# Context tiles amid the scan's taps, some of its sums on other engines, and keys stored by channel halves

## The chip, the cores and the metric

One core of a Trainium2 chip. Its engines run side by side and meet at semaphores only: TensorE (PE in the profile; PEld are its weight loads), VectorE (DVE), ScalarE (ACT), GpSimd (POOL) and SyncE (SP), whose queue issues all DMAs here. The metric is the device time of one execution in microseconds (us).

## The reference

Six residual blocks over x (2 batches of 256 rows, 256 channels) and a context of 4096 rows per batch:

```
x = x + cross_attention_masked(layernorm(x), ctx, ctx, mask)       # 16 heads of 16 channels
x = x + state_scan(layernorm(x))                                   # per channel: 16 states, 256 steps
x = x + mixture_of_experts_top2(layernorm(x))                      # 8 experts, 256 to 256
x = x + cross_attention(layernorm(ctx), layernorm(layernorm(x)))   # 16 heads of 64 channels
x = x + windowed_self_attention(layernorm(x))                      # 16 heads in 4 groups
x = x + mixture_of_experts_top1(layernorm(x))                      # 8 experts, gelu between two layers
```

The scan gates its input, xg = x * sigmoid(x Wg + bg), then per channel d runs s = s A[d] + xg[t] B[d], y[t] = s C[d] + D[d] xg[t]; y + xg goes through a norm with gamma and beta.

## The kernel before, in words

The order of the work is written out by hand, as one instruction list per engine; each wait is an explicit semaphore count. Sums are in fp32, except that the first attention's scores are products of keys and queries split in three bf16 parts.

*Key stage of the first attention (once per batch, lines 1053 to 1076 on TensorE).* The context, transposed, lies in RX. 16 units (i, e) each project 512 keys on 128 channels: two products into one of four PSUM banks. For each unit ScalarE writes the high bf16 part (L766), VectorE the rest (L1603), ScalarE the middle part (L771) and GpSimd the low part (L641). The parts of a unit pair lie in one of four places, and SP stores them to `key_parts` in HBM (L489, 768 KB each). Even units hold channels 0 to 127 (heads 0 to 7), odd ones 128 to 255, so either half is complete only at the end. When all stores have landed, SP loads the keys and queries of head 0 (`head_in`, L497), mask pieces 4 and 5, head 1, and so on. VectorE turns the integer mask pieces into bf16 (`mask_taken`, L1584) between units. TensorE goes on with 16 value tiles (`values`, L1067); behind tile 7 and each later one stands one of the 8 steps of `maximum_scores` for head 0 (L1078), for which VectorE keeps running maxima (L1625). After the last one VectorE splits the maxima in three parts (L1635 to L1644), TensorE turns them (L1092) and the heads begin. During the 16 heads of a batch GpSimd computes vectors and matrix powers that the scan needs (L658 to L673).

*Scan (lines 1170 to 1208 on TensorE, 1667 to 1770 on VectorE).* Steps are cut into 8 blocks of 32. The first gated half (channel half m) is written by VectorE at L1670. `k_terms` and its sum (L1683, L1687) give the 33 tap weights; ScalarE makes a diagonal per tap (L842, a ring of 16 places), and TensorE adds 33 tap products per half into one PSUM bank each (`YP`, L1188). VectorE meanwhile makes `in_terms` (a product of 7 x 16 x 32 = 3584 elements per partition) and sums it, for each of 4 pairs of half and batch (L360, L1697); then the states from block to block (L1715 to L1725); then `out_terms` and its sum for each pair (L366, L1739), added to `YP` at L1744.

*Context tiles.* The context norm for the later cross attention goes in 16 tiles of 512 rows: SP loads one, ScalarE normalizes it (4 operations, L858), TensorE turns it (8 transposes, L1198), ScalarE evicts it with gain and shift (2 operations, L851), SP stores it. This comes behind the last tap on both engines. Behind it TensorE turns y (L1207), ScalarE copies it (L875), and VectorE does the norm (`ln_dve(2)`), gamma, beta and the residual (L1765 to L1769), and the next norm.

*Norms.* `ln_dve` is statistics (L1547), their aggregation (L1550), ScalarE's root (L740), a reciprocal (L1553) and one operation per tile (L1556); `ln_pe` turns the result (L1018). TensorE idles meanwhile.

Of the kernel before, what the change touches and what calls it, by code (L numbers as in the profile page):

```python
# [32 lines left out]
FIRST_MAX_AT = 7  # L33
PIECE_AT = {4: 0, 6: 1, 14: 2}
PIECE_ASKED = {2: 2, 3: 3}
TURNED_PIECES = {1: 4, 3: 5, 5: 6, 7: 7}
# [33 lines left out]
K_READY = 2  # L70
POWERS = 5
# [7 lines left out]
def program(nc, a, out):  # L79

    with ExitStack() as ctx:
# [33 lines left out]
        def banks(name):  # L115
# [16 lines left out]
        qryS = RK[:, 4096:4608].bitcast(BF16).rearrange("p (u k) -> p u k", u=KEY_SLOTS)  # L132
        expS = [PT[:, i, :] for i in range(4)] + [RK[:, 4608 + 512 * i:5120 + 512 * i] for i in range(4)]
# [4 lines left out]
        parts = [v.bitcast(BF16).rearrange("p (m g k) -> p m g k", m=DC, g=3)  # L138
                 for v in (RK[:, 4096:7168], OA[:, 0:12, :].rearrange("p h k -> p (h k)"))]

        def part(i, e, g):
            return parts[i % 2][:, e % 2, g, e // 2 * 512:e // 2 * 512 + 512]
# [91 lines left out]
        kp_d = [[sem(f"keys_dram_{s_}_{e}") for e in range(2)] for s_ in range(2)]  # L234
# [8 lines left out]
        conv, y_turn, y_norm, scan_done = sem("conv"), sem("y_turn"), sem("y_norm"), sem("scan_done")  # L243
        y_done = sem("y_done")
# [99 lines left out]
        terms = [v.rearrange("p (c a n) -> p c a n", c=NBK - 1, a=TAU) for v in flat]  # L344

# [75 lines left out]
        def _(sp):  # L421
# [25 lines left out]
            for b in range(B):  # L447
# [36 lines left out]
                for i in range(NPK // 4):  # L484
                    for m in range(DC):
                        if i * DC + m in PIECE_ASKED:
                            mask_piece(PIECE_ASKED[i * DC + m])
                        sp.wait_ge(kp_l, b * NPK + i * 4 + DC + m + 1 + 2)
                        sp.dma_start(key_parts[bass.ds(b, 1), m, :, :, bass.ds(i * 1024, 1024)]  # L489
                                     .rearrange("b g p k -> p (b g) k"), parts[i % 2][:, m, :, :]).then_inc(kp_d[i % 2][m], 16)  # L490
                if b == 0:
                    sp.wait_ge(qa_d, 32)
                for m in range(DC):
                    for s_ in range(2):
                        sp.wait_ge(kp_d[s_][m], 16 * (2 * b + 2))

                def head_in(h, u):  # L497

                    row = (h % 8) * 16
                    half = h // 8  # L500
                    for n, (lo, hi) in enumerate(((0, 3), (0, 2), (0, 1))):
                        p0, p1 = (0, 48, 80)[n], (48, 80, 96)[n]
                        sp.dma_start(keyS[p0:p1, u, :],
                                     key_parts[bass.ds(b, 1), bass.ds(half, 1), lo:hi, bass.ds(row, 16), :]
                                     .rearrange("a m g p k -> p (a m g) k")).then_inc(ks_in[u], 16)
                        sp.dma_start(qryS[p0:p1, u, :],
                                     qry_parts[bass.ds(half, 1), n:n + 1, bass.ds(row, 16), bass.ds(b * S, S)]
                                     .rearrange("m g p k -> p (m g) k").broadcast_to([16, hi, S])).then_inc(ks_in[u], 16)

                head_in(0, 0)  # L510
# [5 lines left out]
                for h in range(2, KEY_SLOTS):  # L516
                    head_in(h, h)
# [5 lines left out]
                with sp.Fori(1, H // KEY_SLOTS) as p:  # L523
                    for u in range(KEY_SLOTS):
                        sp.wait_ge(a_scored, (b * H + KEY_SLOTS * p + u - KEY_SLOTS + 1) * EXP_STEPS)
                        head_in(KEY_SLOTS * p + u, u)
# [27 lines left out]
            sp.wait_ge(tile_ag, B * 8 * 4)  # L554
            for u in range(4):
                tile_load(u, u, tile_in)
# [61 lines left out]
        def _(pool):  # L618
# [86 lines left out]
            def bank_c(u, n):  # L705
                return scoreC[:, u, 2 * n:2 * n + 2, :].rearrange("p k q -> p (k q)")
# [303 lines left out]
        def _(pe):  # L1010
# [192 lines left out]
            for t in range(NT4):  # L1203
                if t >= 2:
                    pe.wait_ge(y_norm, t - 1)
# [838 lines left out]
```

## Time and profile before

| | us |
|---|---|
| three runs | 2073.53, 2068.78, 2073.84 (median 2073.53) |
| profiled execution, its own time | 2069.27 |
| its span, first to last instruction | 2067.2 |
| TensorE busy | 1931.6 (93%) |
| VectorE busy | 1402.9 (68%) |
| ScalarE busy | 1276.8 (62%) |
| GpSimd busy | 1164.0 (56%) |

The stages by their start, in us: keys of batch 0 at 19.4, its heads at 90.6, keys of batch 1 at 321.9, its heads at 398.4, scan at 643, first experts at 766, cross attention at 799, self attention at 1909, last experts at 2001.
### The profile page before, as it was taken

Reading aid. Unit: us, or ns where it says so; the run is one execution under the profiler, and the core shown is the slowest. Engines: PE = TensorE matmul, PEld = TensorE weight load, DVE = VectorE, ACT = ScalarE, POOL = GpSimd, SP = SyncE. Lnnn points to the kernel's source line nnn. Section 1 sums busy time; section 2 is a strip of 40 time slices with the busy share of each in tenths; the row PEclk is TensorE's granted clock in tenths of the full one; section 3 lists DMA queues with packets and bytes.
Section 4 is the critical chain, followed back from the end, with each engine's and each line's share of the span. In section 5 each row is a group of like instructions: output and inputs, shape, how many; then the busy total and the mean of one; then the engine's idle time right before and its main releaser. Section 6 shows DMA issues by size and latency. Waiting matters only on the chain.

```text
span 2067.2 us, 40984 instructions
## 1 busy us (share of the span) xinstructions
PE 1931.6 (93%) x14216; PEld 1246.2 (60%) x14280; DVE 1402.9 (68%) x1951; ACT 1276.8 (62%) x2016; POOL 1164.0 (56%) x1139
## 2 busy tenths in 40 slices
PE   7899999799997759999999999999999999996988
PEld 3555555555553544676667766686677666774556
DVE  4677774588875964777777777756777767774433
ACT  4377775377774842676776767746766667672221
POOL 5778886778882000475665757554757566575000
PEclk9999999999998759999999999999999999998989
DMA  8632335754412551000000000200000000001100
GB/s 314 177 66 53 62 98 192 204 107 89 98 28 93 175 199 41 9 9 0 8 8 8 8 0 8 89 9 1 8 8 8 0 8 8 8 0 58 56 1 11
DMA packets 57314, 120.03 MB, mean 58 GB/s; under 512 B 7659, under 2 KB 35838, under 8 KB 51455
## 3 DMA queue, kind: packets, MB, share of 16 engines
q1 hardware_dynamic: 57218, 118.79, 20.0%
q8 instruction: 56, 0.92, 0.2%
q14 instruction: 40, 0.33, 0.1%
HBM read 96.48 MB, written 22.28 MB: 57 GB/s over the span
## 4 chain that ended last, share of the span: by engine, by line
PE 85%; DVE 5%; ACT 3%; issue 3%; DMA 1%; POOL 0%; ACTq 0%; SPq 0%; DVEq 0%; POOLq 0%
PE proj_bank L1237 24%; PE turn_bank L1326 12%; PE score_bank L1313 8%; PE proj_bank L1126 6%; PE score_bank L1086 5%; PE proj_bank L1313 4%; PE turn_bank L1111 4%; PE turn_bank L1106 2%; PE proj_bank L1111 2%; PE score_bank L1188 2%; PE score_bank L1354 1%; PE proj_bank L1106 1%; PE turn_bank L1073 1%; PE turn_bank L1526 1%; ACT RX L851 1%
## 5 line engine op out<-in xcount | busy, mean ns | idle before, releaser
L717 POOL TENSOR_TENSOR RV<-RV,RS 128x512 f32<-128x512 f32 x480 | 613.1, 1277 | 67.0 <-ACT RS L898 29.9
L1880 DVE TENSOR_TENSOR RS<-RS,turn_bank 128x1024 f32<-128x1024 f32 (+1 forms) x288 | 314.1, 1156 | 56.1 <-PE turn_bank L1257 56.1
L717 POOL TENSOR_TENSOR RV<-RS 128x512 f32<-128x512 f32 x32 | 41.1, 1284 | 511.1 <-ACT RS L898 511.1
L898 ACT ACTIVATE RS<-RS 128x1024 f32<-128x1024 f32 (+1 forms) x288 | 288.8, 1003 | 5.2 <-DVE RS L1880 4.4
L1326 PE MATMUL turn_bank<-RS,RV 128*64 128x256 f32 x2176 | 257.4, 385 | 7.0 <-DVE OA L1869 7.0
L939 ACT ACTIVATE RS<-score_bank 128x1024 f32<-128x1024 f32 x192 | 179.4, 952 | 102.4 <-DVE WA L1857 52.0
L1237 PE MATMUL proj_bank<-RK,RX 128*128 128x128 f32 x2048 | 240.7, 276 | 1.1 <-issue 1.1
L1237 PEld LDWEIGHTS proj_bank<-RK,RX 128*128 128x128 f32 x2048 | 236.1, 192 | 9.0 <-issue 7.3
L1237 PE MATMUL proj_bank<-RX,RK 128*64 128x512 f32 x1024 | 230.3, 592 | 2.0 <-ACT RK L886 1.2
L658 POOL TENSOR_TENSOR RK<-RK 128x256 f32<-128x256 f32 (+3 forms) x309 | 190.8, 617 | 55.5 <-POOL RK L658 37.1
L1855 DVE TENSOR_TENSOR WA<-score_bank,WA 128x1024 f32<-128x1024 f32 (+1 forms) x160 | 178.9, 1118 | 63.0 <-PE score_bank L1313 57.5
L1326 PEld LDWEIGHTS turn_bank<-RS,RV 128*64 128x64 f32 x2176 | 149.1, 137 | 103.8 <-issue 39.5
L1625 DVE CUSTOM_DVE_ANT_0 OA<-score_bank,RS 128x1024 bf16<-128x1024 f32 x128 | 155.5, 1215 | 61.9 <-PE score_bank L1086 61.9
L1625 DVE CUSTOM_DVE_ANT_0 RK<-score_bank,RS 128x1024 bf16<-128x1024 f32 x128 | 155.7, 1216 | 51.4 <-PE score_bank L1086 49.0
L1313 PE MATMUL score_bank<-QR,RK 64*128 64x256 f32 x1408 | 181.7, 388 | 0.5 <-DVE X L416 0.5
L1086 PE MATMUL score_bank<-RS,RK 96*128 96x512 bf16 x512 | 154.8, 383 | 11.7 <-issue 6.5
L1855 DVE TENSOR_TENSOR WA<-proj_bank,WA 128x1024 f32<-128x1024 f32 x96 | 117.6, 1225 | 60.1 <-PE proj_bank L1313 57.1
L1313 PEld LDWEIGHTS score_bank<-QR,RK 64*128 64x128 f32 x1408 | 131.9, 188 | 30.9 <-issue 14.8
L1237 PEld LDWEIGHTS proj_bank<-RX,RK 128*64 128x64 f32 x1024 | 73.5, 137 | 119.9 <-issue 93.2
L939 ACT ACTIVATE RS<-proj_bank 128x1024 f32<-128x1024 f32 x96 | 98.5, 1026 | 74.0 <-DVE WA L1855 74.0
L1111 PE MATMUL turn_bank<-RK,RS 128*128 128x256 bf16 x704 | 135.7, 275 | 7.9 <-issue 4.8
L801 ACT ACTIVATE RK<-turn_bank 128x512 f32<-128x512 f32 x192 | 111.7, 599 | 36.6 <-PE turn_bank L1111 36.4
(288 smaller groups left out, 3217.5 us busy)
## 6 DMA issues: line engine op xcount, KB each, us to landing
RX<-ctx_dram SPq DMA_DIRECT2D x32, 512.0 KB, 5.1
RS<-key_parts SPq DMA_DIRECT2D x32, 384.0 KB, 4.8
RX<-ctxT_dram SPq DMA_DIRECT2D x8, 1024.0 KB, 9.8
RS<-mask_dram SPq DMA_DIRECT2D x8, 1024.0 KB, 7.0
RS<-key_parts SPq DMA_DIRECT2D x32, 256.0 KB, 4.8
RS<-maskT_dram SPq DMA_DIRECT2D x8, 1024.0 KB, 6.0
context_normed<-RX SPq DMA_DIRECT2D x16, 512.0 KB, 3.8
RX<-context_normed SPq DMA_DIRECT2D x16, 512.0 KB, 7.1
```

Source lines behind the costliest of these rows:

```text
L658: tap(lambda: pool.tensor_tensor(dst, lo, hi, ALU.add))
L717: pool.tensor_tensor(acc[:, u, :], bank_c(u, 0) if n == 1 else acc[:, u, :], bank_c(u, n), ALU.add)\
L898: act.activation(e, e, ACT.Exp).then_inc(c_exp, 1)
L939: act.activation(x, score_banks(n).rearrange("p j (i q) -> p j i q", q=S), ACT.Copy).then_inc(c_kept, 1)
L1086: mm = pe.matmul([WIDE0, WIDE1][i % 2][:, k * 512:(k + 1) * 512], qryS[0:96, u, t * P:(t + 1) * P], keyS[0:96, u, c * 1024 + k * 512:c * 1 ...
L1111: mm = pe.matmul(bank[:, k * S:(k + 1) * S], keyS[:, u, (2 * n + k) * P:(2 * n + k + 1) * P], qryS[:, u, :], start=False, stop=True, skip_ ...
L1237: mm = pe.matmul(PJ[n % 2][rows_[0]:rows_[1], o[0]:o[1]], l, r, start=st, stop=sp_, skip_group_check=rows_[1] - rows_[0] < P)
L1313: mm = pe.matmul(score_banks(s_)[:, j, i * S:(i + 1) * S], keyC[64 * j:64 * j + 64, u, n * P:(n + 1) * P], (QD if u == j else QX)[64 * j:6 ...
L1326: mm = pe.matmul(OPC[64 * j:64 * j + 64, 0:S], valC[:, k, 64 * u:64 * u + 64], scoreC[:, u, k, :], start=k < 2, stop=k >= NKC - 2, skip_gr ...
L1625: dve.tensor_tensor_reduce(unread[i % 2], [WIDE0, WIDE1][i % 2][:, :], maskb[:, t, c * 1024:(c + 1) * 1024], 1.0, NEG, ALU.add, ALU.max, m ...
L1855: ins = dve.tensor_tensor(run, bank, run, ALU.max)
L1880: dve.tensor_tensor(x, x, TP[0][:, S:2 * S].unsqueeze(1).broadcast_to(list(x.shape)), ALU.add)\
```

## The change

Keys: unit j now takes channel half j // 8 and key block j % 8, so the half of heads 0 to 7 comes first; stores go by unit pairs; head 0 is loaded behind store 5, the queries of heads 0 to 3 behind stores 1 to 4; the score steps for the maxima start behind value tile 4.

Scan: four of 16 context tiles come ahead of the taps (two of them ahead of the norm's transposes), five amid the 66 taps, seven behind them. GpSimd makes the first of four input products and sums it by halving; VectorE makes three. TensorE adds up batch 0's output products by 16 products with the identity per half. GpSimd adds beta to X; VectorE centres with gamma first and applies the reciprocal in one operation together with the residual.

Norms: `at_work` issues products with the identity into an unused bank, behind semaphores of the norm's steps, at four norms.

```
-FIRST_MAX_AT = 7
-PIECE_AT = {4: 0, 6: 1, 14: 2}
+FIRST_MAX_AT = 4
+PIECE_AT = {4: 0, 6: 1, 13: 2, 15: 3}
 PIECE_ASKED = {2: 2, 3: 3}
...
+TILE_EVERY = 12
+TILES_FIRST = 4
+TILES = B * 8
...
+        terms_of = [v.rearrange("p (k n) -> p k n", n=NST) for v in flat]
...
         @block.sync
+                for q in range(NPQ):
+                    if q in PIECE_ASKED:
+                        mask_piece(PIECE_ASKED[q])
+                    sp.wait_ge(kp_l, b * NPK + 2 * q + 2 + 2)
+                    sp.dma_start(key_parts[bass.ds(b, 1), q // 4, :, :, bass.ds(q % 4 * 1024, 1024)]
+                                 .rearrange("b g p k -> p (b g) k"), parts[q % PLACES]).then_inc(kp_d[q % PLACES], 16)
+                    if b == 0 and q == 1:
+                        sp.wait_ge(qa_d, 32)
+                    if 1 <= q <= KEY_SLOTS:
+                        queries_in(q - 1, q - 1)
+                    if q == 5:
+                        for k in range(PLACES):
+                            sp.wait_ge(kp_d[k], 16 * (2 * b + 1))
+                    if 5 <= q <= 6:
+                        keys_in(q - 5, q - 5)
                 mask_piece(4)
                 mask_piece(5)
-                head_in(1, 1)
+                keys_in(2, 2)
...
+            sp.wait_ge(tile_ag, TILES * 4)
+            for u in range(4):
+                tile_load(u, u, tile_in)
             sp.wait_ge(pa_x, QT * B)
...
         @block.gpsimd
+            pool.wait_ge(gated, 1)
+            pool.wait_ge(turned_weights, 1)
+            t_ = terms_in[0]
+            in_terms(pool, t_, 0, 0).then_inc(p_terms, 1)
+            for n, w in enumerate((16, 8, 4, 2, 1)):
+                pool.wait_ge(p_terms, n + 1)
+                dst = t_[..., 0:w] if w > 1 else ST[:, 0, :, 0, :].unsqueeze(3)
+                pool.tensor_tensor(dst, t_[..., 0:w], t_[..., w:2 * w], ALU.add).then_inc(p_terms, 1)
+            pool.wait_ge(gate_w_in, 48)
+            pool.wait_ge(ln_norm, NT4 * 2)
+            for t in range(NT4):
+                pool.tensor_tensor(X[:, t, :], X[:, t, :], beta_r, ALU.add).then_inc(x_shifted, 1)
...
         @block.scalar
+                for k in range(PLACES):
+                    act.wait_ge(kp_d[k], 16 * (2 * b + 2))
                 maxima_rows(0, 0)
...
+            act.wait_ge(tile_shift, 1)
+            tile_normed(0, 0)
+            tile_normed(1, 1)
             ln_sqrt(1)
+            tile_turned(0, 0)
+            tile_turned(1, 1)
             ln_evac(1)
+            tile_normed(2, 2)
...
+            tile_normed(3, 3)
+            tile_turned(2, 0)
             act.wait_ge(conv, K_READY)
             for j in range(DC * (TAU + 1)):
...
+                if j % TILE_EVERY == TILE_EVERY - 1:
+                    e = TILES_FIRST + j // TILE_EVERY
+                    tile_normed(e, e % 4)
+                    tile_turned(e - 1, (e - 1) % 2)
+            for e in range(TILES_FIRST + DC * (TAU + 1) // TILE_EVERY, TILES):
+                tile_normed(e, e % 4)
+                tile_turned(e - 1, (e - 1) % 2)
+            tile_turned(TILES - 1, 1)
+            for m in range(DC):
+                act.wait_ge(y_summed, m + 1)
+                act.activation(Y[:, m, 0, :], YP[m][:, 0:S], ACT.Copy).then_inc(y_first, 1)
...
         @block.tensor
+            def at_work(sem_, count, n):
+                pe.wait_ge(sem_, count)
+                for _ in range(n):
+                    pe.matmul(S0[:, 0:P], ident[:, :], ident[:, :], start=True, stop=True)
+            def through_statistics(k):
+                at_work(ln_stat, NT4 * k + 1, 4)
+                at_work(ln_aggr, NT4 * k + NT4, 3)
+                at_work(ln_rstd, k + 1, 4)
...
+            turn_tile(0)
+            turn_tile(1)
             pe.wait_ge(pa_x, QT * B)
+            pe.wait_ge(tile_out, 2 + 4)
             ln_pe(1, 1)
...
+            for m in range(DC):
+                pe.wait_ge(conv, STATES_READY + m + 1)
+                for n in range(NST):
+                    mm = pe.matmul(YP[m][:, TAU:S], ident[:, :], terms_of[m][:, :, n], start=False, stop=(n == NST - 1),
+                                   skip_group_check=True)
+                mm.then_inc(y_summed, 1)
...
+            at_work(ln_stat, NT4 * 2 + NT4, 3)
+            at_work(ln_norm, NT4 * 2 + 1, 6)
+            at_work(scan_done, 1, 6)
+            through_statistics(3)
+            pe.wait_ge(tile_out, TILES * 2 + 4)
             ln_pe(3, 2)
...
+            through_statistics(6)
             ln_pe(6, 4)
...
+            through_statistics(7)
             ln_pe(7, 5)
...
         @block.vector
+            first, second = scan(in_terms(dve, terms_in[1], 0, 1)), scan(in_terms(dve, terms_in[2], 1, 0))
+            n_ = in_sum(1, first)
+            dve.wait_ge(conv, n_)
+            third = scan(in_terms(dve, terms_in[1], 1, 1))
+            in_sum(2, second)
+            dve.wait_ge(conv, third)
+            n_ = scan(dve.tensor_reduce(ST[:, 1, :, 1, :], terms_in[1], AX.X, ALU.add))
+            dve.wait_ge(p_terms, 6)
...
+            made = [scan(out_terms(dve, terms[i], i % DC, i // DC)) for i in range(3)]
+            dve.wait_ge(conv, made[2])
+            summed = [scan(dve.tensor_reduce(y_sums[:, 0, :, :], terms[2], AX.X, ALU.add))]
+            dve.wait_ge(y_summed, 1)
+            made.append(scan(out_terms(dve, terms[0], 1, 1)))
+            dve.wait_ge(conv, made[3])
+            summed.append(scan(dve.tensor_reduce(y_sums[:, 1, :, :], terms[0], AX.X, ALU.add)))
+            for m in range(DC):
+                dve.wait_ge(conv, summed[m])
+                dve.wait_ge(y_first, m + 1)
+                dve.tensor_tensor(blocks(Y[:, m, 1, :], 1, NBK), blocks(YP[m][:, S:2 * S], 1, NBK), y_sums[:, m, :, :],
+                                  ALU.add).then_inc(y_done, 1)
...
+            for t in range(NT4):
+                dve.wait_ge(ln_aggr, NT4 * 2 + t + 1)
+                dve.scalar_tensor_tensor(out=XN[:, t, :], in0=YT[:, t, :], scalar=mv[:, t, 0:1], in1=gamma_r,
+                                         op0=ALU.subtract, op1=ALU.mult).then_inc(ln_norm, 1)
...
             for t in range(NT4):
                 dve.wait_ge(ln_norm, NT4 * 2 + t + 1)
+                dve.wait_ge(x_shifted, t + 1)
+                dve.scalar_tensor_tensor(out=X[:, t, :], in0=XN[:, t, :], scalar=rstd[:, t:t + 1], in1=X[:, t, :],
+                                         op0=ALU.mult, op1=ALU.add).then_inc(scan_done, 1)
```

## Rows read from the trace of the kernel before

**Rows 1.** Timeline, TensorE at the score steps: start, duration, operation, [idle before, releaser].

```profile
66.05 0.61 PE L1086 MATMUL score_bank<-RS,RK 96*128 96x512 bf16 x2 [4.56 <-DMA RK<-query_parts]
...
89.83 0.29 PE L1095 MATMUL score_bank<-QR 128*32 128x128 bf16 x2 [4.19 <-DVE QR L1644]
...
374.23 1.01 PE L1086 MATMUL score_bank<-RS,RK 96*128 96x512 bf16 x2 [6.51 <-issue]
...
397.63 0.29 PE L1095 MATMUL score_bank<-QR 128*32 128x128 bf16 x2 [3.95 <-DVE QR L1644]
```

**Rows 2.** Timeline, SP's queue: the first load of keys in batch 1.

```profile
366.58 0.62 SPq L503 DMA_DIRECT2D RS<-key_parts  x1
```

**Rows 3.** Groups by line, VectorE, scan: shapes, count | busy us, mean ns.

```profile
L360 DVE TENSOR_TENSOR RS<-RK,RS 128x3584 f32<-128x3584 f32 x4 | 15.4, 3883 | 0.0
...
L1715 DVE TENSOR_TENSOR RS<-RS 128x512 f32<-128x512 f32 x12 | 11.8, 1024 | 0.0
```

**Rows 4.** Timeline, VectorE: second gating product, tap terms' sum, states, end of states.

```profile
656.34 0.69 DVE L1670 TENSOR_TENSOR RK<-OA,RV 128x512 f32<-128x512 f32 x1 [1.18 <-ACT RV L834]
...
658.33 1.22 DVE L1687 TENSOR_REDUCE RS<-RS 128x64 f32<-128x1024 f32 x1
...
689.96 1.98 DVE L1715 TENSOR_TENSOR RS<-RS 128x512 f32<-128x512 f32 x2
...
709.85 0.36 DVE L1730 COPY RK<-score_bank 128x64 f32<-128x64 f32 x2
```

**Rows 5.** Timeline: TensorE's taps of one half; ScalarE's tiles 14 and 15.

```profile
660.04 16.08 PE L1188 MATMUL score_bank<-RK 128*128 128x512 f32 x66 [1.82 <-ACT RK L842]
...
734.43 2.14 ACT L858 ACTIVATE RX<-RX,RS 128x256 f32<-128x256 f32 x4
...
737.72 2.14 ACT L858 ACTIVATE RX<-RX,RS 128x256 f32<-128x256 f32 x4
```

**Rows 6.** Timeline: last addition to y, last addition to X, next transposes.

```profile
741.51 0.39 DVE L1744 TENSOR_TENSOR RK<-score_bank,RS 128x224 f32<-128x224 f32 x1
...
753.77 0.42 DVE L1769 TENSOR_TENSOR X<-X,OA 128x256 f32<-128x256 f32 x1
...
757.90 1.97 PE L1018 MATMUL turn_bank<-ident,OA 128*128 128x128 f32 x8 [12.80 <-DVE OA L1556]
```

**Rows 7.** Windows: length, busy (count) PE, PEld, DVE, ACT, POOL; clock, DMA, GB/s.

```profile
692.90:742.80 49.90, 28.42 (x128) 22.80 (x127) 48.94 (x47) 49.14 (x88) 0.00 (x0) 0.55 0.82 279
742.80:771.70 28.90, 15.34 (x48) 10.83 (x49) 15.04 (x58) 5.94 (x11) 0.00 (x0) 0.53 0.52 185
...
1988.00:2005.00 17.00, 11.81 (x38) 9.01 (x38) 5.14 (x21) 2.68 (x4) 0.00 (x0) 0.51 0.00 0
```

**Rows 8.** Timeline, TensorE: first products of the two expert stages.

```profile
766.45 5.42 PE L1223 MATMUL turn_bank<-RV,OA 128*128 128x512 f32 x8
771.71 3.60 PE L1223 MATMUL proj_bank<-RV,OA 128*128 128x512 f32 x8
...
2001.19 5.86 PE L1526 MATMUL turn_bank<-OA,RV 128*128 128x512 f32 x8
```

**Rows 9.** Groups by line, GpSimd: shapes, count | busy us, mean ns.

```profile
L673 POOL TENSOR_TENSOR RK<-RS 128x1024 f32<-128x1024 f32 x40 | 112.7, 2818 | 7.1 <-POOL QR L658 2.9 <-POOL WA L658 2.9 <-POOL RS L658 1.1
L658 POOL TENSOR_TENSOR RK<-RK 128x256 f32<-128x256 f32 x103 | 75.3, 731 | 18.4 <-POOL RK L665 11.2 <-POOL RK L658 7.1
...
L665 POOL TENSOR_TENSOR RK<-QR 128x512 f32<-128x512 f32 x32 | 40.8, 1275 | 2.9 <-POOL QR L658 2.7 <-POOL RS L658 0.2
```

**Rows 10.** Timeline, GpSimd and VectorE at two splits of the maxima.

```profile
88.49 1.26 POOL L665 TENSOR_TENSOR RK<-QR 128x512 f32<-128x512 f32 x1
88.59 1.19 DVE L1644 TENSOR_TENSOR QR<-nm,QR 128x2 bf16<-128x2 f32 x1
...
131.76 0.17 DVE L1644 TENSOR_TENSOR QR<-nm,QR 128x2 bf16<-128x2 f32 x1
```

**Rows 11.** One line of VectorE: duration ns min/median/max, first and last start, form.

```profile
L1860 DVE TENSOR_TENSOR RK<-WA x32: 691/692/694, 836.2 to 1864.8; 128x512 f32<-128x512 f32 x32
```

More of the change, by code:

```diff
@@ L483, in _, with queries_in, keys_in @@
                              .rearrange("b p h n -> p b h n")).then_inc(scan_in, 16)
[L484 to L500, printed above, removed]
+                def queries_in(h, u):
+                    for n, (lo, hi) in enumerate(((0, 3), (0, 2), (0, 1))):
+                        p0, p1 = (0, 48, 80)[n], (48, 80, 96)[n]
+                        sp.dma_start(qryS[p0:p1, u, :],
+                                     qry_parts[bass.ds(h // 8, 1), n:n + 1, bass.ds(h % 8 * 16, 16), bass.ds(b * S, S)]
+                                     .rearrange("m g p k -> p (m g) k").broadcast_to([16, hi, S])).then_inc(ks_in[u], 16)
+                def keys_in(h, u):
                     for n, (lo, hi) in enumerate(((0, 3), (0, 2), (0, 1))):
@@ L810, in exps @@
                         maxima_rows(h + 1, (u + 1) % KEY_SLOTS)
+                for k in range(PLACES):
+                    act.wait_ge(kp_d[k], 16 * (2 * b + 2))
                 maxima_rows(0, 0)
@@ L1172, in _ @@
             pe.wait_ge(gate_w_in, 48)
+            pe.wait_ge(tile_out, 4 + 4)
             for m in range(DC):
@@ L1728, in _ @@
             dve.wait_ge(tap_mm, DC * (TAU + 1))
+            assert count[0] == STATES_READY
             for m in range(DC):
-                dve.tensor_copy(Y[:, m, :, 0:TAU], YP[m][:, :].rearrange("p (b k) -> p b k", b=B)[:, :, 0:TAU])\
-                    .then_inc(y_done, 1)
-            made, summed = [], []
-            def out_sum(i):
-                bb, m = divmod(i, DC)
-                dve.wait_ge(conv, made[i])
-                if i >= 2:
-                    dve.wait_ge(y_done, DC + i - 1)
-                summed.append(scan(dve.tensor_reduce(y_sums[:, i % 2, :, :], terms[i % 3], AX.X, ALU.add)))
@@ L1741, in out_added @@
-            def out_added(i):
-                bb, m = divmod(i, DC)
-                dve.wait_ge(conv, summed[i])
-                dve.tensor_tensor(blocks(Y[:, m, bb, :], 1, NBK), blocks(YP[m][:, bb * S:(bb + 1) * S], 1, NBK),
-                                  y_sums[:, i % 2, :, :], ALU.add).then_inc(y_done, 1)
-            for i in range(B * DC):
-                bb, m = divmod(i, DC)
-                if i >= 3:
-                    dve.wait_ge(conv, summed[i - 3])
-                made.append(scan(out_terms(dve, terms[i % 3], m, bb)))
-                if i:
-                    out_sum(i - 1)
-                if i > 1:
-                    out_added(i - 2)
```

167 lines of the change are left out of this document (78 added, 89 removed).

## The prediction, made before the change was run

> **What bounds the kernel now.** I read the page first (TensorE busy 93% of a span of 2067.2 us), then the chain of waits, then the stages in which TensorE waits or its clock is low. It is the bound nearly everywhere; the change touches the places where it is not.
>
> *Key stages.* TensorE projects 16 value tiles, and the first score step for the row maxima stands behind the eighth. In batch 0 it waits 4.56 us there for the first head's DMAs, and later 4.19 us for VectorE's last maximum; in batch 1 the two waits are 6.51 and 3.95 us [rows 1]. Behind the longer wait the same two score products take 1.01 us instead of 0.61, at the lower clock. The load they wait for was issued at 366.58 us in batch 1, behind all eight stores of the keys [rows 2].
>
> *Scan.* From 659.5 us on VectorE is never idle: 4 input products of 3.88 us and as many sums, 20 us of states, 4 output products and 4 sums [rows 3, 4]. Beside it ScalarE makes the tap diagonals and then normalizes the 16 context tiles, at 3.29 us each [rows 5]. Both chains end near 742 us, and TensorE, which stood idle for 12.8 us, gets the next norm's data at 757.9 [rows 6].
>
> *The restart of TensorE.* Around the norms at 742.8 to 771.7 and 1988 to 2005 us the mean granted clock is 0.53 and 0.51, so nearly all of it is 1.2 GHz, behind idle stretches [rows 7]. The first 8 instructions of the expert products take 5.42 us there and the next 8 take 3.60 [rows 8].
>
> The profiled execution took 2069.27 us, and the sum starts from that. The runs' median is 2073.53, 4.3 above it, so I add 2 at the end.
>
> **Keys by channel halves: -24 us.** The same 32 products, but the half with heads 0 to 7 is complete after 8 of 16 units. SP now issues the queries behind stores 1 to 4 (12 small DMAs of some 0.6 us of queue each; the stores come 3.5 us apart, so they fit between), and the first head's keys behind store 5, once stores 0 to 3 have landed; before, they stood behind store 7. Taking some 5 us from issue to landing (the page's median is 4.8), they are there at about 52 us in batch 0 and 359 in batch 1. The score steps move from the eighth value tile to the fifth, which ends at 55.9 and 361.9. So the first wait goes (4.56 and 6.51). The second goes too (4.19 and 3.95): four value tiles, 4 x 1.73 us, now stand behind the last step and cover its maximum, a mask piece and five small operations, some 5 us. Late next is the mask for the turned scores, issued behind store 7: VectorE meets it one step after the start and may stall some 4 us, inside the same cover. The four waits are 19.2 us; the restarts at the low clock behind them give 1 to 1.5 us each: 24. Bounds: 0 (the keys come late, behind stores and masks) to 26. ScalarE's new wait for all stores stands before the first row copy, 20 us behind the last store: nothing. The heads behind it move as a whole; GpSimd, which copies the values for each head, is needed only 7 us into the first.
>
> **Scan, VectorE: less work, a later start.** It loses one input product with its sum (2 x 3.8 = 7.6 us), and TensorE takes two output sums (7.6). Against this stands what GpSimd does beside it. GpSimd starts its product when the first gated half is there, 1.2 us before VectorE multiplies the second. Its price: 1.275 us for 512 elements and 0.731 for 256 are 2.1 us per 1000, so 7.8 us for 3584, and 4.0, 2.1, 1.1, 0.65 and 0.4 for the five halvings; by the product of 1024 at 2.82 the first would be 9.9 [rows 9].
>
> What overlap costs: VectorE's subtraction L1644 of 2 elements, both inputs in SBUF, issued at 88.59 us while a GpSimd product ran from 88.49 to 89.75, took 1.19 us and ended with it; elsewhere it takes 0.17 [rows 10]. The gating products, the tap terms and the input products all have both inputs in SBUF. So I let each wait for the GpSimd instruction in flight: the second gating product for GpSimd's whole product (+6.7), the tap terms for the first halving (+3.9), the input products for the next two and the addition of beta (+2.7). Low end 0, high end all of GpSimd's 17 to 19 us; I take 13.3. By the Trainium skill (SBUF — State Buffer, "Who interferes with whom") a VectorE instruction with two SBUF inputs and a GpSimd instruction that reads SBUF exclude each other for a whole instruction; the trace agrees with its 1.19 us, and by the rule the sum stays as it is here.
>
> One more us comes from the two context tiles turned ahead of the gate: their eviction waits for SP's mark, which stands behind the eight weight loads (646.6 us), and the norm's transposes and the gate stand behind the eviction. So the tap terms are ready at 671.2 instead of 659.5 [rows 4], and the states end at 709.8 - 7.6 + 13.3 + 1 = 716.5.
>
> **Scan, TensorE and ScalarE.** From 671.2 the taps take TensorE 2 x 16.1 us and the two identities as before [rows 5], and five tiles 1.07 each: done at 710. ScalarE needs 66 x 0.30 + 5 x 3.5 = 37.3: 709. Seven tiles remain (four of 16 lie before the taps): 7 x 3.29, and one turn: TensorE is free at 732.5. Only then come its sums: per channel half 16 fp32 products of 224 columns, two instructions each, whose moving operand steps 64 bytes. No row shows TensorE so. Low end: 0.83 us per 1000 columns and instruction, as in the expert products at the full clock [rows 8]: 6 us a half, 8 with the restart. High end for one read per column: side by side, 512 elements take 0.692 us (L1860) and 3584 take 3.883 (L360), which is 1.04 ns each and 0.16 us; L1715 reads 512 at that step in 1.024 [rows 3, 11], which is 1.7 ns each. I take 1.7, since it looks like the memory's price and not one engine's: 12.1 us a half, ending at 744.6 and 756.7. By the Trainium skill (SBUF — State Buffer, "Door 1: The DMA port swizzle") accesses that cross to a new 16-byte line each pay a penalty; the trace agrees for VectorE, and no run shows it for TensorE.
>
> VectorE waits for the first half, since its fourth product reuses that place: 744.6 + 2 x 3.85 = 752.4. Its last addition waits for ScalarE's copy of the second half: done at 757.6, before at 741.9 [rows 6]: +15.7.
>
> **Norm after the scan: -6.1.** From the last addition to the last X it took 12.3 us [rows 6]: four turns and copies, statistics, a table load, four norms, twelve operations of 0.42. Now half of the rows are turned early, the table load (1.28) lies beside the centring, GpSimd has long added beta, and one operation per tile follows the reciprocal: 1.5 to the last copy, 2.5 to centred tiles and root, 2.2 to X: 6.2. The scan as a whole: +9.6.
>
> **Dummy products during the norms: -14.** They stand on TensorE where it idles, some 0.2 us each, and the last four end before VectorE's four norms (1.38 us): no cost. If they hold the clock at 2.4 GHz, the transposes fall from 1.97 to 1.05 (0.75 on the path), the gate logits from 5.9 to 3.1, the first products from 5.42 and 5.86 to 3.60 [rows 6, 8]: 5.3 after the scan, 5.8 before the last experts, and without logits 3.0 before self attention. Bounds: 0 (not held) to 15.
>
> **Sum:** 2069.3 - 24 + 9.6 - 14.1 = 2040.8, plus 2: **2043 us**, by itself 2036 to 2049.
>
> **Rivals.**
> *Sums at full speed (0.2).* The halves end at 740.8 and 746.9, VectorE's own 7.7 us decide, 749.4: 8.3 less, 2035. For it: no row has the stride on TensorE.
> *GpSimd runs freely beside VectorE (0.1).* Tap terms 10.6 earlier and all behind them: 2032. For it: most L1644 take 0.17; against: those met no GpSimd instruction.
> *The clock is not held (0.1).* In the tile stretch, with 8 transposes every 3.3 us, its mean is 0.55 [rows 7]. The 14 us stay: 2057.
> *The keys bring a third (0.08).* Loads late behind stores and masks: 2059. Against it: the margin of 3 us.
> *Two strided reads per column and instruction (0.05):* 3.4 ns, 24.5 us more: 2067, no change.
> *Slower (0.04).* The same sums above 3.85 ns per column: 32 products x 2 x 224 columns are 14.3 us per ns, behind the last tile and covered by nothing but VectorE's 8 us; from there on the 30.5 us down to 2043 are gone, at 4.5 ns it is 2083. Against: no strided row of any engine is above 1.7.
>
> **Chances.** The forecast 0.43, the rest as above. A measurement here tells 0.3%, 6 us, from no change, so faster is under 2067.3: the forecast and four rivals, 0.91; no change 0.05; slower 0.04. The range 2029 to 2060 leaves out the last two and some of the tails.
>
> **What would show it.** Keys: score steps without a wait from 56 and 362 us, head 0 some 11 and 24 us before 90.6 and 398.4. The lock: a second gating product of 7 us, tap terms of 5. The stride: 12 us for a half's sums, and VectorE idle before its fourth product. The clock: 2.4 GHz through the norms. The forecast is wrong if GpSimd's product and VectorE's overlap at full speed, if the score steps still wait, or if a half's sums take 6 us or 24.

## The result, and the profile after

The changed kernel takes 2062.49 us in the median of seven runs (2056.62 to 2062.99), the kernel before 2073.53 beside it (2068.78 to 2074.21, seven runs): a ratio of 0.9946, interval 0.9934 to 0.9957. It is 11 us faster where 30.5 were forecast, and outside the range. Its profiled execution took 2062.93 (span 2061.1). The profiled execution of before is among its faster runs, so between the two profiles only 6.1 us of span differ:

| stage, by the profiles | forecast, us | measured, us |
|---|---|---|
| up to the first key product | 0 | -1.2 |
| keys of both batches, up to head 0 | -24 | -8.1 (-4.55 and -3.55) |
| heads of both batches | 0 | +1.0 (-0.8 and +1.8) |
| scan, to the last X | +9.6 | +8.1 |
| norm, logits, first two expert products | -5.3 | -3.1 |
| cross attention | 0 | -2.1 |
| norm before self attention | -3.0 | -2.2 |
| self attention | 0 | +1.5 |
| norm, logits, first two last-expert products | -5.8 | 0.0 |
| sum | -28.5 | -6.1 |

The stages up to the first key product and of the cross attention moved by 1.2 and 2.1 us, though no edit is aimed at them; no term covers them.

*Keys.* Timeline of TensorE at the score steps (start, duration, operation, [idle before, releaser]); it answers to [rows 1].

```profile
56.13 0.60 PE L1138 MATMUL score_bank<-RS,PT 96*128 96x512 bf16 x2 [1.14 <-DMA RS<-key_parts]
...
68.10 1.04 PE L1138 MATMUL score_bank<-RS,PT 96*128 96x512 bf16 x2 [3.15 <-DVE mpart L1703]
68.92 3.08 PE L1125 MATMUL turn_bank<-WA,RX 128*128 128x256 f32 x8
...
355.53 0.59 PE L1138 MATMUL score_bank<-RS,PT 96*128 96x512 bf16 x2 [0.15 <-issue]
...
371.24 1.03 PE L1138 MATMUL score_bank<-RS,PT 96*128 96x512 bf16 x2 [6.90 <-DVE mpart L1703]
```

The steps start where they were forecast, at 56.13 and 355.53 us, nearly without a wait. Some steps later TensorE stands still for 3.15 and 6.90 us, for a maximum of VectorE, and goes on at the lower clock: 3.08 us for a value tile that took 1.89 in the steps before. What VectorE does in that time, on its own timeline:

```profile
65.53 1.38 DVE L1666 TENSOR_SCALAR RK<-RS 128x2048 bf16<-128x2048 int32 x1 [5.20 <-DMA RS<-maskT_dram]
...
366.65 3.39 DVE L1666 TENSOR_SCALAR RK<-RS 128x2048 bf16<-128x2048 int32 x1 [6.93 <-DMA RS<-maskT_dram]
...
391.85 0.43 DVE L1691 BATCH_NORM_STATS2 RS<-RX 128x6 f32<-128x256 f32 x1 [2.85 <-DMA RX<-ctx_dram]
```

It waits for piece 4 of the turned mask, which stands in its list between the second score step's maximum and the third. SP had asked for it 10 to 13 us before (timeline of SP's queue):

```profile
55.30 1.30 SPq L470 DMA_DIRECT2D RS<-maskT_dram  x2
...
353.89 0.96 SPq L470 DMA_DIRECT2D RS<-maskT_dram  x2
```

The DMA engines have no time left there. Windows of the stages (length, busy and count of PE, PEld, DVE, ACT, POOL, then granted clock, DMA share, GB/s):

```profile
38.00:80.00 42.00, 37.50 (x147) 26.98 (x146) 20.95 (x27) 15.22 (x26) 33.58 (x26) 0.96 1.02 321
340.00:368.00 28.00, 24.19 (x96) 17.03 (x94) 10.05 (x13) 11.62 (x20) 21.55 (x18) 1.00 1.05 346
```

*Scan.* VectorE, which answers to [rows 4, 6]: second gating product, tap terms, the first two input products, fourth output product, last addition to y, last X.

```profile
649.63 6.19 DVE L1748 TENSOR_TENSOR RK<-OA,RV 128x512 f32<-128x512 f32 x1 [2.17 <-ACT RV L890]
655.85 4.90 DVE L1761 TENSOR_TENSOR RS<-QR 128x1024 f32<-128x1024 f32 x1
...
661.92 9.24 DVE L371 TENSOR_TENSOR RS<-RK,RS 128x3584 f32<-128x3584 f32 x2
...
735.22 3.89 DVE L377 TENSOR_TENSOR RS<-RS,WA 128x3584 f32<-128x3584 f32 x1 [13.12 <-PE score_bank L1267]
...
747.80 0.39 DVE L1817 TENSOR_TENSOR RK<-score_bank,RS 128x224 f32<-128x224 f32 x1 [4.47 <-ACT RK L913]
...
752.33 1.67 DVE L1837 SCALAR_TENSOR_TENSOR X<-OA,rstd,X 128x256 f32<-128x256 f32 x4
```

GpSimd beside it, its product and its five halvings:

```profile
647.53 7.73 POOL L371 TENSOR_TENSOR RS<-RK,RS 128x3584 f32<-128x3584 f32 x1 [20.22 <-DVE RK L1748]
655.34 16.70 POOL L730 TENSOR_TENSOR RS<-RS 128x1792 f32<-128x1792 f32 x5
```

The gating product that took 0.69 us before [rows 4] takes 6.19 and ends 0.6 us behind GpSimd's product; the tap terms take 4.90 instead of 1.23. TensorE, the sums and the first expert products, answering to [rows 6, 8]:

```profile
722.91 24.36 PE L1267 MATMUL score_bank<-RS,ident 128*128 128x224 f32 x64
...
757.96 1.04 PE L1070 MATMUL turn_bank<-ident,OA 128*128 128x128 f32 x8
...
763.16 5.40 PE L1299 MATMUL turn_bank<-RV,OA 128*128 128x512 f32 x8
768.39 3.60 PE L1299 MATMUL proj_bank<-RV,OA 128*128 128x512 f32 x8
...
1983.40 5.06 PE L1056 MATMUL score_bank<-ident 128*128 128x128 f32 x22 [1.31 <-DVE stats L1625]
1988.26 1.71 PE L1070 MATMUL turn_bank<-ident,OA 128*128 128x128 f32 x8
...
1994.80 6.20 PE L1604 MATMUL turn_bank<-OA,RV 128*128 128x512 f32 x8
```

12.18 us a half, as forecast, and VectorE idle for 13.12 us in front of its fourth product. The transposes behind the scan's norm now run at the full clock (1.04), but the first expert products still take 5.40 and 6.20. The 22 dummies in front of the last experts (L1056, at the lower clock) end at 1988.46 us, and the transposes stand behind them: they begin 6.16 us after the last product of the stage before, where it was 4.50 in the kernel before. In front of the self attention it is 5.12 instead of 4.21.

*Clock.* Windows around three norms and in the self attention, columns as above; [rows 7] had one mean for each of two such stretches.

```profile
750.80:754.00 3.20, 3.20 (x17) 3.20 (x17) 3.17 (x9) 0.57 (x2) 0.00 (x0) 0.50 0.00 0
754.20:764.20 10.00, 9.26 (x71) 8.38 (x70) 3.88 (x18) 2.58 (x4) 0.00 (x0) 1.00 0.01 2
764.40:767.70 3.30, 3.30 (x5) 1.30 (x4) 2.53 (x14) 0.23 (x1) 0.00 (x0) 0.51 0.00 0
1897.70:1900.90 3.20, 3.20 (x15) 3.20 (x16) 2.65 (x12) 0.20 (x1) 1.47 (x1) 0.50 0.86 294
1982.90:1989.60 6.70, 6.20 (x29) 6.20 (x30) 3.25 (x13) 0.45 (x2) 0.00 (x0) 0.50 0.00 0
1989.60:1993.00 3.40, 2.71 (x20) 2.37 (x18) 0.00 (x0) 2.23 (x3) 0.00 (x0) 1.00 0.00 0
1993.00:1999.50 6.50, 6.50 (x14) 3.84 (x15) 1.15 (x6) 0.69 (x1) 0.00 (x0) 0.50 0.00 0
1934.98:1941.82 6.84, 6.84 (x30) 4.75 (x32) 0.69 (x1) 1.62 (x2) 0.00 (x0) 0.50 0.00 0
```

The clock is low for the first 3.2, 3.2 and 6.7 us of the norms in which the dummies run, then full. It falls again around the gate logits (products of 8 columns and of one row): behind the scan some 1 us after the expert products begin, before the last experts already within the logits. In the self attention it falls for 6.8 us while TensorE is never idle.

### The profile page after: what moved, and what is told of

Same layout as the page of the kernel before. It is cut to its first block, busy times and chain, and to the rows that moved or that the text cites. A ratio compares the mean times of both kernels' runs of the same rounds, so it can differ in the third digit from the quotient of the medians.

```text
span 2061.1 us, 41190 instructions
## 1 busy us (share of the span) xinstructions
PE 1955.7 (95%) x14376; PEld 1264.5 (61%) x14440; DVE 1394.1 (68%) x1937; ACT 1273.8 (62%) x2018; POOL 1190.3 (58%) x1149
## 4 chain that ended last, share of the span: by engine, by line
PE 87%; DVE 4%; ACT 3%; DMA 2%; issue 2%; SPq 1%; POOL 1%; DVEq 0%; ACTq 0%; POOLq 0%
PE proj_bank L1313 24%; PE turn_bank L1402 12%; PE score_bank L1389 8%; PE proj_bank L1178 6%; PE score_bank L1138 5%; PE proj_bank L1389 4%; PE turn_bank L1163 4%; PE turn_bank L1158 2%; PE proj_bank L1163 2%; PE score_bank L1257 1%; PE score_bank L1430 1%; PE proj_bank L1158 1%; PE score_bank L1267 1%; DMA RS<-maskT_dram 1%; DMA key_parts<-OA 1%
## 5 line engine op out<-in xcount | busy, mean ns | idle before, releaser
L1138 PE MATMUL score_bank<-RS,PT 96*128 96x512 bf16 x512 | 154.2, 382 | 13.8 <-DVE mpart L1703 12.4
L834 ACT ACTIVATE RK<-turn_bank 128x512 f32<-128x512 f32 x224 | 130.6, 598 | 36.9 <-PE turn_bank L1163 36.7
L1163 PE MATMUL turn_bank<-PT,RS 128*128 128x256 bf16 x704 | 135.3, 274 | 8.8 <-issue 4.6
```

The costliest lines, as they stand in the source:

```text
L1138: mm = pe.matmul([WIDE0, WIDE1][i % 2][:, k * 512:(k + 1) * 512], qryS[0:96, u, t * P:(t + 1) * P], keyS[0:96, u, c * 1024 + k * 512:c * 1 ...
L1163: mm = pe.matmul(bank[:, k * S:(k + 1) * S], keyS[:, u, (2 * n + k) * P:(2 * n + k + 1) * P], qryS[:, u, :], start=False, stop=True, skip_ ...
```

## The experiments

The ratio is to the kernel before on the same chip. The changed kernel is 0.9946. The kernel before took 2072.98, 2074.48 and 2072.03 us on the three chips of the experiments, so kernels from different chips are compared by their ratios. "Stage" is from one of ScalarE's table loads to the next, which stand at the same places in each kernel.

**The keys without the rest.** The kernel before with only the key stage of the change: the stores, loads and score steps by channel halves.

```
-FIRST_MAX_AT = 7
-PIECE_AT = {4: 0, 6: 1, 14: 2}
+FIRST_MAX_AT = 4
+PIECE_AT = {4: 0, 6: 1, 13: 2, 15: 3}
 ...
```

> The kernel before with the keys by channel halves alone (scan, tiles and norms as before, no dummies). Theory M: the keys bring 7 us, since the turned mask now comes late for VectorE, the whole 2065 to 2068 us. Rival F (the keys bring the forecast's 24 us, and another part of the change takes it away): 2048 to 2051 us.

Measured: 2061.71, ratio 0.9940 (0.9922 to 0.9958). The waits are there without the scan's part (3.29 and 3.14 us for the maximum). So the keys bring some 11 to 12 us, and the rest of the change, gains and losses together, nothing that can be told.

**Mask pieces taken late.** VectorE takes pieces 4 and 5 behind score steps 4 and 5 (counted from 0; before 1 and 3), pieces 6 and 7 behind the split; the engines that read them later wait for them.

```
-TURNED_PIECES = {1: 4, 3: 5, 5: 6, 7: 7}
+TURNED_PIECES = {4: 4, 5: 5}
+LATE_PIECES = (6, 7)
 ...
+                    for i in late:
+                        mask_taken(b, i)
```

> The changed kernel with one edit: VectorE takes the pieces 4 and 5 of the turned mask after score steps 4 and 5 (not 1 and 3) and the pieces 6 and 7 behind the split of head 0's maxima; TensorE and ScalarE wait for these two at the places of head 0 that read them. Theory M (the late mask stands in VectorE's queue in front of the row maxima, and TensorE waits for those): TensorE's waits of 3.15 and 6.90 us in the middle of the score steps and the slow clock behind them go, head 0 starts at 79 to 80.5 us instead of 84.87, batch 1 brings another 7 to 9 us, the whole 2048 to 2052 us. Rival D (the stage is bound by the bytes that the DMA queues must move before head 0, so the wait only moves into head 0): TensorE waits inside head 0 for the same pieces, the whole 2058 to 2063 us.

Measured: 2052.12, ratio 0.9897 (0.9883 to 0.9912). Its timeline of TensorE, from the first score step to the end of the first head, has these waits above 0.4 us in the two batches:

```profile
56.17 0.60 PE L1141 MATMUL score_bank<-RS,PT 96*128 96x512 bf16 x2 [0.91 <-DMA RS<-key_parts]
...
80.01 0.39 PE L1166 MATMUL turn_bank<-PT,RS 128*128 128x256 bf16 x2 [0.55 <-ACT PT L823]
...
83.63 0.61 PE L1141 MATMUL score_bank<-RS,PT 96*128 96x512 bf16 x2 [1.92 <-DVE mpart L1709]
...
96.93 0.23 PE L1150 MATMUL score_bank<-QR 128*32 128x128 bf16 x1 [2.54 <-DVE QR L1728]
...
370.31 0.60 PE L1141 MATMUL score_bank<-RS,PT 96*128 96x512 bf16 x2 [0.44 <-DVE mpart L1709]
...
379.02 0.39 PE L1166 MATMUL turn_bank<-PT,RS 128*128 128x256 bf16 x2 [0.55 <-ACT PT L823]
...
381.88 0.60 PE L1141 MATMUL score_bank<-RS,PT 96*128 96x512 bf16 x2 [1.16 <-DVE mpart L1709]
...
385.59 0.63 PE L1141 MATMUL score_bank<-RS,PT 96*128 96x512 bf16 x2 [2.46 <-DVE mpart L1709]
```

The long waits in the steps are gone; head 0 comes at 80.01 and 379.02 us instead of 84.87 and 388.33. So it was the order of VectorE's list. In batch 0 nearly all of it is given back inside head 0: its last mask piece is there at 80.67 us, the head waits for VectorE (1.92 and 2.54 us), and the heads of batch 0 end at 310.89 instead of 311.81. The gain is batch 1's.

**Mask pieces asked for first.** As the one before, and SP asks for pieces 4 and 5 ahead of the second head's keys, and for 6 and 7 ahead of the third's.

```
-                    if 5 <= q <= 6:
-                        keys_in(q - 5, q - 5)
-                mask_piece(4)
+                    if q == 5:
+                        keys_in(0, 0)
+                    if q == 6:
+                        mask_piece(4)
                 mask_piece(5)
+                keys_in(1, 1)
```

> As the kernel in which VectorE takes the turned mask's pieces late, and besides SyncE asks for the first two pieces behind stores 6 and 7, ahead of the second head's keys. Theory (in batch 0 the late pieces, not VectorE's queue, now hold the first head, as SyncE asks for them late): the pieces land 2.3 to 4.6 us earlier, the waits of 1.92 and 2.5 us in batch 0's first head go, the whole kernel is some 3 us below the kernel with the late pieces (2052): 2049. Rival (the DMA engines are busy all through from 38 to 80 us in batch 0, so the order of asking only moves which transfer is late): the keys of the second head or the last piece come as late as before, no change beyond 1 us, 2052.

Measured: 2058.28, ratio 0.9910 (0.9897 to 0.9922): no gain, as the rival had it, rather a loss of some 3 us. The last piece comes later (VectorE takes it at 82.36 us instead of 80.67, and TensorE waits 3.16 us in head 0 instead of 1.92), and in batch 1 a tile of context comes late for head 0 (a wait of 5.77 us). But the rival's reason, the volume, is not shown: no run had fewer bytes, and the kernel holds another. The pieces lie in two places in turn, so SP may ask for piece 6 only when VectorE has taken piece 4 (`sp.wait_ge(mask_ready, 8 * b + i - 1)`), and that stands behind score step 4 here, however early piece 4 lands. VectorE and SP in this run:

```profile
67.09 3.40 DVE L1674 TENSOR_SCALAR RK<-RS 128x2048 bf16<-128x2048 int32 x1
```

```profile
70.53 2.61 SPq L471 DMA_DIRECT2D RS<-maskT_dram  x2
```

SP asks 0.04 us after VectorE is done with piece 4 (70.49 us). With the late pieces alone it was done at 67.98 us and SP asked at 68.01; in the changed kernel 66.91 and 66.93. So asking for pieces 4 and 5 earlier could not bring 6 and 7 forward. They came later here because VectorE's cast took 3.40 us and not 1.22, beside a GpSimd product (last section). How much of head 0's wait is this chain and how much the full DMA engines stays open.

**No product on GpSimd.** The scan's four input products and sums on VectorE, the rest as changed.

```
-            in_terms(pool, t_, 0, 0).then_inc(p_terms, 1)
-            for n, w in enumerate((16, 8, 4, 2, 1)):
-                ...
+            for i in range(DC * B):
+                made.append(scan(in_terms(dve, terms_in[i % 3], m, bb)))
+                if i:
+                    in_sum(i - 1)
```

> The changed kernel with the first input product and its sum back on VectorE (GpSimd only adds beta to X). Theory L (GpSimd's product locks VectorE's instructions with two SBUF inputs, and TensorE's taps, tiles and sums behind the tap terms set the end): second gating product 0.69 instead of 6.19 us, tap terms 1.23 instead of 4.90, taps start about 9 us earlier and so does all behind them, the whole 2052 to 2055 us although VectorE gets 7.7 us more work. Rival V (VectorE's chain sets the end, and the product was worth taking from it): states end within 2 us of before, the whole 2061 to 2066 us.

Measured: 2051.42, ratio 0.9888 (0.9869 to 0.9907). VectorE in it:

```profile
651.87 0.69 DVE L1739 TENSOR_TENSOR RK<-OA,RV 128x512 f32<-128x512 f32 x1 [2.16 <-ACT RV L881]
652.60 1.23 DVE L1752 TENSOR_TENSOR RS<-QR 128x1024 f32<-128x1024 f32 x1
...
654.99 7.68 DVE L371 TENSOR_TENSOR RS<-RK,RS 128x3584 f32<-128x3584 f32 x2
...
726.90 3.89 DVE L377 TENSOR_TENSOR RS<-RS,WA 128x3584 f32<-128x3584 f32 x1 [5.88 <-PE score_bank L1258]
```

With 7.7 us more work VectorE is not later: its gating product, tap terms and first input products are back at 0.69, 1.23 and 7.68 us, which is 5.50 + 3.67 + 1.56 = 10.7 us of waiting behind GpSimd saved, and y is done 11.1 us sooner after the heads. By the Trainium skill (SBUF — State Buffer, "Who interferes with whom") such instructions exclude each other for a whole instruction; the trace agrees, with the 6.19 us that ended with GpSimd's 7.73.

**TensorE's sums read contiguously.** The same buffers, but read as if the 16 states lay side by side, so the halves add up the wrong terms.

```
-        terms_of = [v.rearrange("p (k n) -> p k n", n=NST) for v in flat]
+        terms_of = [v.rearrange("p (n k) -> p k n", n=NST) for v in flat]
```

> The changed kernel, but TensorE's 64 sum instructions read the same buffers in contiguous columns instead of columns 64 bytes apart, so the two halves of batch 0's sums add up the wrong terms. Theory (the step of 64 bytes costs TensorE what it costs VectorE): the 64 instructions fall from 24.4 us to some 12 (12.2 us less, 0.83 us per 1000 columns), VectorE waits some 6 us less before its fourth product and the last X comes 8 to 10 us earlier; the whole kernel some 2053. Rival (the 24.4 us are fp32's own price at this size, whatever the step): the sums stay within 1 us of 24.4 and the whole kernel at 2062.

Measured: 2058.64, ratio 0.9922 (0.9909 to 0.9935). The sums and VectorE's wait for their first half:

```profile
719.33 13.84 PE L1267 MATMUL score_bank<-RS,ident 128*128 128x224 f32 x64
```

```profile
727.15 3.89 DVE L377 TENSOR_TENSOR RS<-RS,WA 128x3584 f32<-128x3584 f32 x1 [7.98 <-PE score_bank L1267]
```

24.36 us became 13.84. The first half ended at 727.15, 7.8 us after its start; the second took the remaining 6.0, or 0.84 ns per column and instruction against 1.70 with the step of 64 bytes. So the step doubles TensorE's time. A lower clock is not behind it: both second halves ran at a granted clock of 1.00, the changed kernel's with 16 instructions in 5.8 us and this one's with 32 in 5.95 (windows of the one and of the other):

```profile
735.20:741.00 5.80, 5.80 (x16) 3.11 (x16) 5.74 (x2) 0.38 (x1) 0.00 (x0) 1.00 1.06 388
```

```profile
727.15:733.10 5.95, 5.95 (x32) 5.67 (x30) 5.92 (x2) 0.38 (x1) 0.00 (x0) 1.00 1.00 348
```

The prediction had named a rule for it (SBUF — State Buffer, "Door 1: The DMA port swizzle", in the Trainium skill) that only VectorE's rows bore out; this run shows a price for a step of 64 bytes on TensorE too, while the rule's 16 bytes were not tried. The scan's stage fell by 10.2 us (105.74 to 95.58), yet the whole by 4 to 5 only: the self attention took 65.81 us instead of 59.74 (below).

**Half of the sums on TensorE.** Without GpSimd's product, and TensorE sums one half of batch 0, VectorE the other three pairs.

```
-            for m in range(DC):
-                pe.wait_ge(conv, STATES_READY + m + 1)
+            pe.wait_ge(conv, STATES_READY + 1)
 ...
+            s1 = out_sum(1, 1, 0, made1)
```

> As the kernel without GpSimd's product (the scan's four input products on VectorE), and TensorE sums only the first channel half of batch 0; VectorE sums the other three. Theory (in the changed scan TensorE's second half of sums, 12.2 us, is the late chain at the end, and VectorE's one more sum of 3.85 us costs less): y is done some 5 to 6 us earlier than without GpSimd's product (739.9 us there), so the whole kernel is some 2046. Rival (VectorE is the late chain again, since the states end late): no gain, 2051 or 2 us above it.

Measured: 2047.52, ratio 0.9860 (0.9846 to 0.9874). VectorE is never idle from the states to y; the scan's stage takes 87.39 us, against 95.16 with both halves on TensorE and 95.64 before the change. So the second half on TensorE cost 7.8 us; whether the first is a gain was not tried by itself.

**No dummies.** All dummy products left out.

```
-            at_work(ln_stat, NT4 * 2 + NT4, 3)
-            at_work(ln_norm, NT4 * 2 + 1, 6)
-            at_work(scan_done, 1, 6)
-            through_statistics(3)
-            through_statistics(6)
-            through_statistics(7)
```

> The changed kernel without any of the dummy matmuls during the norms. Theory S (by the stages of the two traces they bring 3.1 us after the scan, 2.2 before self attention and nothing before the last experts): 2066 to 2069 us. Rival F (the forecast's 14 us, hidden in the trace by something else that got slower): 2074 to 2077 us. Rival N (they bring nothing; the clock would have risen at the same places): 2061 to 2064 us.

Measured: 2066.60, ratio 0.9972 (0.9962 to 0.9982). They bring 4 to 5 us of the forecast 14. By the profiles: first experts' norm 3.4 us (17.76 to the second expert product, 14.40 with them), before self attention 2.3 (13.85 and 11.56), before the last experts 0.1 (19.94 and 19.87), less 1.6 in the self attention (58.17 and 59.74).

**Fewer dummies.** Without the group that waits for the norms' factor.

```
-                at_work(ln_rstd, k + 1, 4)
```

> The changed kernel without the last of the three groups of dummy products in each norm (those that wait for the norms' factor). Theory (the last group ends 1.0 and 1.9 us after the last norm and so delays the turns of X, while the clock is low behind the norm anyway): 1 us less at the norm before self attention and 1.9 at the one before the last experts, whole kernel some 2059 to 2060. Rival (the last group holds the clock): the first products behind the norms take 1 to 2 us more each, the whole kernel 2063 to 2066.

Measured: 2066.19, ratio 0.9964 (0.9952 to 0.9976): no gain, rather a small loss. The turns of X do come 1.0 and 1.7 us earlier at the two norms (4.17 and 4.50 us after the last product, against 5.12 and 6.16), as the theory says, but the clock is low where it was full. Before the last experts it stays down through the transposes and logits, and the stage takes 19.87 us as with the group; behind the scan it falls within the logits, 15.58 us instead of 14.40; the self attention takes 61.28 instead of 59.74. So this group delays and holds the clock, and the two nearly cancel.

**Late pieces and half of the sums together.** Both edits above in one kernel.

```
+LATE_PIECES = (6, 7)
+            pe.wait_ge(conv, STATES_READY + 1)
```

> The late mask pieces (2052.1 by itself, 10.4 less than the changed kernel) together with the scan that has no product on GpSimd and one half of the sums on TensorE (2047.5, 15.0 less). Theory (the two lie in different stages, so they add): 2062.5 - 10.4 - 15.0 = 2037, by itself 2034 to 2041. Rival (one gives back what the other brings, by the low clock in the self attention, whose stage took 65.8 us in the profile of the half on TensorE and 59.7 in that of the late pieces): 2042 to 2046.

Measured: 2040.44 (2033.18 to 2047.04), ratio 0.9855 (0.9834 to 0.9876). It is some 30 us below the kernel before. By the medians the two add up to within 3.5 us of the 2037, but this chip is the faster one: by the ratios they would give 0.981, which lies outside the interval, and 0.9855 is hardly below the 0.9860 of the half on TensorE alone. That the two add is not shown; by the ratios the rival comes nearer, though not by its reason, since the self attention took only 59.75 us in the profile, that of the fastest of its four runs.

**No dummies in front of the self attention**, and in a second kernel none in front of the last experts either, both on top of the one before.

```
-            through_statistics(6)
```

> As the kernel with the late pieces and the half on TensorE, but without the dummy products of the norm before the self attention. Theory (these products change when the clock falls inside the self attention: with them this stage took 59.7 to 65.8 us from one table load to the next in seven profiles, without any dummies 58.2 in three): the norm takes 2.8 us more, the self attention is back at 58.2, 1.5 to 7.6 us less; whole kernel 1 us above to 5 us below the one with them. Rival (the length of that stage varies for another reason): the stage takes 59 to 66 us here too and the whole kernel is 2 to 3 us above the one with them.

```
-            through_statistics(7)
```

> As the one before, and besides without the dummy products of the norm before the last experts. Theory (they bring nothing there: that stage took 12.4 us without them and 11.6 to 13.8 with them): within 1 us of the one before. Rival (they save part of the 5.8 us forecast there): 2 to 6 us above it.

Measured: 2041.98, ratio 0.9853 (0.9837 to 0.9870), and 2043.24, ratio 0.9860 (0.9843 to 0.9877). No difference can be told. But the stage of the self attention is 58.15 and 58.17 us in these profiles, as in the three others without dummies there (58.17 to 58.21), and 59.74 to 65.81 in all eight with them. It goes with the time at 1.2 GHz inside it: 3.4 us in the five, 6.8 where the stage takes 59.7, 10.2 where it takes 61.3 and 20.5 where it takes 65.8. The granted clock inside it, in the kernel with half of the sums on TensorE (with dummies) and in the first of these two:

```profile
1895.00:1919.20 24.20, 22.53 (x209) 12.65 (x207) 15.75 (x34) 2.57 (x3) 0.00 (x0) 1.00 0.09 35
1919.20:1939.70 20.50, 20.50 (x108) 12.22 (x106) 1.94 (x3) 5.63 (x8) 0.00 (x0) 0.50 0.00 1
```

```profile
1915.00:1919.00 4.00, 4.00 (x27) 3.19 (x24) 0.00 (x0) 1.62 (x2) 0.00 (x0) 0.68 0.00 0
1919.00:1922.50 3.50, 3.50 (x37) 2.00 (x34) 0.69 (x1) 1.33 (x2) 0.00 (x0) 0.87 0.00 0
```

20.5 us at 1.2 GHz with dummies, some 3.4 without. What the dummies gain in the norm's stage (40.3 to 43.1 us with them in the eight profiles, 42.9 to 45.2 without) they give back here, in part or wholly. Why the length of the fall follows what was done some 30 us earlier stays open.

## Why the prediction was wrong, by its own steps

- **Keys, -24: the step that failed is "VectorE meets it one step after the start and may stall some 4 us, inside the same cover".** The stall was seen and nearly sized (5.20 and 6.93 us), but the cover was not there. The four value tiles stand behind the last step in TensorE's queue. The stall holds the maximum of an early step, whose bank a later step needs, and TensorE takes its list in order. New waits of 3.15 and 6.90 us, 1.6 and 1.9 us at the low clock behind them (1.04 + 3.08 and 1.03 + 3.40 us against 0.60 + 1.89), and 1.3 us of waits at the first steps: 14.9 of the 24, which leaves 9.1; measured 8.1. Besides, batch 1's first head waits 2.35 us for VectorE, which waits for a context tile (0.49 before); that is its heads' +1.8. Late pieces bring back some 10 us. The rest is batch 0, where the mask holds head 0 itself. The stall was longer than the 4 us counted because I took loads at 5 us from issue to landing, near the median of the page, in a stretch with a DMA share of 1.0: the mask pieces were there 10 and 13 us after SP had asked.
- **Dummies, -14.1: "no cost" failed, and the first products were mis-sized.** The last four dummies did not end before VectorE's norms: the transposes came 0.9 and 1.7 us later than without them. And I let the clock stay up from the norm to the expert products. It is down in the first 3.2 to 6.7 us of each norm, and falls again around the logits: 5.40 and 6.20 us for the first products where 3.60 was taken. Measured 5.3 in the profiles, and 1.5 lost in the self attention.
- **Scan, +9.6: right**, measured +8.1, by the mechanisms named: the lock (10.7 us on three instructions, forecast 13.3), the stride (12.18 a half, forecast 12.1), and the norm's short tail (5.8 us, forecast 6.2). GpSimd's halvings took 16.70 us where 8.2 were reckoned from rows without VectorE beside them; they were no later than the sum that waits for them.
- **Rivals.** "The keys bring a third" comes nearest to the keys, for another reason: the keys were there in time, the mask pieces that VectorE waits for in its list were not. "The clock is not held" is right behind the logits and wrong at the transposes. I had the two as alternatives, each by itself within the range, and left out that they add up: 16 and 10 us missed together (15.9, and 8.8 plus the 1.5 lost in the self attention).

## What to carry to other kernels

Work that stands behind a wait in an in-order queue covers only what is late after it: to claim a cover, name the instruction that waits and check that the cover stands ahead of it in the same queue. Behind a busy stretch of DMA take the time to landing from that stretch, not from the page's median. A product moved to GpSimd can cost VectorE more than it takes from it: here 10.7 us of waits for 7.7 us of work. Where a queue reuses its buffers, an earlier request for one transfer does not bring the next one forward, if that waits for the buffer to be read.

## What the runs showed of the hardware

- A moving operand in columns 64 bytes apart costs TensorE 1.70 ns per column and fp32 instruction, contiguous 0.84, both at a granted clock of 1.00. The lower clock hardly touched the first: its first half, with a clock of 0.54 in the first 4.1 us, took 12.3 us and the second 12.1; contiguous, the first half took 7.8 and the second 6.0.
- TensorE's clock fell to 1.2 GHz in the self attention in all thirteen profiles, behind or among products of 32 rows and of one row, and stayed down for 3.4 to 20.5 us. In the changed kernel TensorE was busy without a gap from 1931.5 us, 3.5 us before the fall, and its gaps in the 12 us before that were 0.52 us at most.
- A VectorE cast with one input waited for GpSimd too: the mask piece of batch 1, issued at 366.65 us, took 3.39 us and not 1.38. GpSimd's timeline has a product from 366.19 to 368.96 us; 1.1 us behind it, at 370.04, the cast ends. In the kernel with late pieces two such casts of 3.59 and 3.83 us also end 1.1 us behind a GpSimd product. So some 2 of the 6.90 us that TensorE waited are this.

```profile
366.19 2.77 POOL L691 TENSOR_TENSOR RK<-RS 128x1024 f32<-128x1024 f32 x1 [0.18 <-POOL RS L676]
```
